# Batch 0's rows loaded first on two queues, the other batches' keys between the direct products, and padded key rows

## The chip, the cores and the metric

The program runs on the 8 cores of one Trainium2 chip. Each core computes 256 of the 2048 output rows and shares nothing with the others while it runs. A core has TensorE (PE, with its weight loads PEld), VectorE (DVE), ScalarE (ACT), GpSimd (POOL) and SyncE (SP), and DMA transfers are issued here from SP's and ACT's queues. The metric is the device time in microseconds of the slowest core.

## The reference

Two layers, each a cross-attention and a mixture of experts on 4 batches of 512 rows of 128. What matters here is the first attention, at whose start the change lies:

```python
def _L0_xattn_ref(query, key, value, Wq, bq, Wk, bk, Wv, bv, Wo, bo):   # 16 heads of 8
    q = (query @ Wq + bq).reshape(B, Nq, 16, 8).transpose(0, 2, 1, 3)
    k = (key @ Wk + bk).reshape(B, Nk, 16, 8).transpose(0, 2, 1, 3)     # Nk = 154
    v = (value @ Wv + bv).reshape(B, Nk, 16, 8).transpose(0, 2, 1, 3)
    attn = softmax(einsum('bhqd,bhkd->bhqk', q, k) * 8 ** -0.5)
    return einsum('bhqk,bhkd->bhqd', attn, v) ... @ Wo + bo

x = x + _L0_xattn_ref(_layernorm(x), ctx, ctx, ...)   # then top-1 experts, a second
x = x + _L0_ffn_ref(_layernorm(x), ...)               # attention, and top-4 experts
```

## The kernel before

Every core computes the first attention for all four batches (its routing needs the whole sequence), its own batch first, as batch 0; everything later only for its own 256 rows. Each engine has its own instruction stream, written out by hand in "beats", and waits on semaphores. Within an engine the order is fixed.

Queries and keys are split into a high and a low fp16 part, and three products of parts stand stacked in 96 partitions: `kst` holds the keys and `qst` the queries. Four heads go into one head group `g`. Their 616 keys lie side by side.

**Batch 0, the direct way.** ACT's queue loads `wkv` (ready signalled by `ld_wkv`), constants (`ld_cf0`), the query weights (`ld_wf0`). SP's queue loads batch 0's context (`ld_c0`), its rows `xs` (`ld_x0`), the other contexts (`ld_ctx`), rows of batches 1 to 3 (`ld_x1` and on). DVE spreads `wkv` into `wk3` (L1178), TensorE multiplies it with the context (L658, four products). ACT copies a high part `kh` (L456), DVE subtracts it (L1184, `kk`) and writes `kst` head by head (L1191). For the queries: DVE takes each row's mean and variance (`stats`, L1152 to L1157), POOL the power -1/2 (L395), DVE normalises (`scaled`, L1164), TensorE transposes (`turn_in`, L678), ACT copies to `lnT0` (`turned`, L479), TensorE makes four direct products with `wq3` (L715), one for each head group. ACT, which has spread the query weights into `wq3` (L460), copies their high parts (`direct_high`, L465). DVE subtracts the first two (`direct_low`, L1200), TensorE and ACT the other two (L895, L470).

**Batches 1 to 3, by way of DRAM.** One product for the keys of all three (L710, 462 columns) is split into `kp` (ACT L497, DVE L1196), written to `k_parts` by three DMAs (L323), each of rows of 462 fp16 numbers, 924 bytes, and read back head by head into `kst` by four DMAs (`stack_keys`, L355). Queries go the same way through `q_parts` (L329, rows of 1024 bytes; L336).

SP's queue holds these DMAs in a fixed order: the ones rows (L315, and L318, which waits for POOL's third memset of `keys`, L408, which waits for `kd_st`, the end of L1191), the three writes of keys, a wait for all of them, the four reads, the queries' first parts of batch 1, and then `load_negated(0)` (L351). This last one brings the negated row maxima (`negm`, L549) into `qst`, and the first score product (L777) waits for it.

**From there on.** TensorE makes products for the row maxima (L763) that DVE reduces (L1209), then scores (L777) that ACT exponentiates (L520), then attended values (L790), job by job, 8 jobs of two head groups. `stay_awake` issues products of zeros (L651) in places where TensorE would have nothing to do; `AWAKE` counts them.

## Time and profile before

| | |
|---|---|
| Median of 3 runs | 156.26 us (155.2 to 156.64) |
| The profiled execution's own time | 156.15 us |
| Its span on the slowest core (core 0) | 153.2 us; the other cores 150.7 to 152.9 us |
| Busy on core 0: PE, DVE, ACT, POOL | 92%, 68%, 56%, 22% |

The span runs from a core's first to its last instruction. The profiled execution's own time is 2.95 us above the longest span. Times in the rows are us from the start of the span of the core named.

### The profile page before, as it was taken

The page shows a single profiled execution, that of the slowest core. Times are in us where ns is not written, and L with a number is a line of the kernel's source. Part 1 is how long each engine was busy: PE and PEld are TensorE (multiplying, and loading weights), DVE is VectorE, ACT ScalarE, POOL GpSimd, SP SyncE. Part 2 cuts the span into 40 slices and gives each one's busy share as a digit, 9 for nine tenths or more (in the row PEclk, how much of TensorE's full clock was granted, in tenths as well). Part 3 has the DMA queues.
Part 4 walks back from the last instruction along what each step waited for, and adds up shares of the span by engine and source line. Part 5 has one row for each costly group of instructions (what it writes and reads, how often), then busy time and mean ns, then how long its engine had stood idle before and what let it go on. Part 6 is the DMA issues. An engine that isn't in the chain of part 4 may idle for free.

```text
span 152.9 us, 2725 instructions; the slowest of 8 cores (150.7 to 153.2 us)
## 1 busy us (share of the span) xinstructions
PE 139.6 (91%) x943; PEld 79.3 (52%) x943; DVE 103.4 (68%) x300; ACT 86.3 (56%) x189; POOL 34.4 (22%) x42
## 2 busy tenths in 40 slices
PE   6899998779898989999799998999999999999892
PEld 1643857233442443444244635233497689977791
DVE  4698779867866866969769742436465586364892
ACT  3359434566666756846567557787130588326920
POOL 5639983973002920001000000000000300001000
PEclk9999999999999999999999999999999999999999
DMA  4861215321394582050220260000000000000001
GB/s 89 185 219 36 69 30 130 84 69 34 81 266 157 151 216 110 0 166 0 62 104 0 51 239 4 4 0 0 0 0 4 0 0 0 4 0 0 2 0 34
DMA packets 7552, 9.95 MB, mean 65 GB/s; under 512 B 2060, under 2 KB 6148, under 8 KB 7412
## 3 DMA queue, kind: packets, MB, share of 16 engines
q1 hardware_dynamic: 6980, 9.33, 21.7%
q10 hardware_dynamic: 560, 0.46, 1.2%
q8 instruction: 7, 0.11, 0.3%
q14 instruction: 5, 0.04, 0.1%
HBM read 8.06 MB, written 1.67 MB: 64 GB/s over the span
## 4 chain that ended last, share of the span: by engine, by line
PE 62%; DMA 14%; DVE 10%; SPq 5%; ACT 3%; issue 3%; POOL 1%; DVEq 0%; ACTq 0%
PE banks L790 13%; PE banks L777 9%; PE banks L763 6%; DMA k_parts<-kp 4%; DMA asked<-negm 4%; DVE mx L1209 3%; PE banks L1092 3%; PE banks L1027 3%; PE banks L1001 3%; PE banks L1121 2%; PE banks L966 2%; SPq L355 2%; DMA wkv<-w_kv 2%; DMA asked<-q_parts 2%; PE banks L828 2%
## 5 line engine op out<-in xcount | busy, mean ns | idle before, releaser
L1209 DVE TENSOR_REDUCE mx<-banks 128x4 f32<-128x616 f32 x64 | 48.7, 795 | 16.9 <-PE banks L763 16.8
L520 ACT ACTIVATE pt<-banks 128x512 f32<-128x512 f32 x80 | 45.2, 593 | 20.1 <-PE banks L777 19.9
L777 PE MATMUL banks<-asked,keys 128*128 128x512 f16 x80 | 29.9, 383 | 1.8 <-DMA asked<-negm 1.1
L763 PE MATMUL banks<-keys,asked 128*128 128x308 f16 x128 | 27.1, 296 | 2.3 <-DVE mx L1209 1.3
L790 PE MATMUL banks<-pt,v 128*32 128x512 f32 x192 | 25.6, 605 | 0.0
L777 PEld LDWEIGHTS banks<-asked,keys 128*128 128x128 f16 x80 | 8.0, 102 | 22.1 <-ACT pt L520 14.9
L434 POOL TENSOR_TENSOR rstd<-ve,consts_f 128x2 f32<-128x2 f32 x3 | 2.2, 720 | 74.1 <-DVE ve L1157 57.9
L763 PEld LDWEIGHTS banks<-keys,asked 128*128 128x128 f16 x128 | 11.6, 100 | 13.0 <-DVE mx L1209 4.0
L403 POOL TENSOR_SCALAR xn<-xs,mv,rstd 128x128 f32<-128x128 f32 x12 | 9.4, 797 | 0.3
L555 ACT ACTIVATE oT<-banks 128x512 f32<-128x512 f32 x8 | 4.8, 597 | 8.1 <-PE banks L790 8.1
L651 PE MATMUL banks<-zeros 128*128 128x512 bf16 x24 | 8.1, 481 | 1.2 <-DVE zeros L1172 1.2
L431 POOL TENSOR_SCALAR xr<-xr,w_first_s 128x2048 f32<-128x2048 f32 x1 | 5.4, 5448 | 13.1 <-DMA xr<-xT 13.1
L695 PEld LDWEIGHTS banks<-wkv,ctx_wide 112*128 112x128 f32 x64 | 7.8, 192 | 0.3
L695 PE MATMUL banks<-wkv,ctx_wide 112*128 112x36 f32 x64 | 7.8, 270 | 0.0
L790 PEld LDWEIGHTS banks<-pt,v 128*32 128x32 f32 x192 | 3.8, 108 | 6.2 <-issue 3.8
L1309 DVE TENSOR_TENSOR mxr<-banks,lnT 128x256 f32<-128x256 f32 x8 | 3.3, 421 | 5.5 <-PE banks L847 5.3
L818 PE MATMUL banks<-consts_f,oT 128*128 128x128 f32 x32 | 4.9, 276 | 0.3 <-ACT oT L555 0.2
L395 POOL TENSOR_TENSOR rstd<-ve,consts_f 128x4 f32<-128x4 f32 x4 | 4.1, 1022 | 4.4 <-DVE ve L1157 4.3
L651 PEld LDWEIGHTS banks<-zeros 128*128 128x128 bf16 x24 | 2.8, 118 | 4.4 <-issue 2.2
L1152 DVE BATCH_NORM_STATS2 st<-xs 128x6 f32<-128x128 f32 x20 | 4.4, 279 | 0.8 <-DMA xs<-x 0.8
L966 PE MATMUL banks<-w_late_s,mxr 128*128 128x128 f32 x32 | 4.9, 288 | 0.0
L1027 PE MATMUL banks<-v,pt 128*128 128x130 f32 (+1 forms) x40 | 4.8, 270 | 0.0
(211 smaller groups left out, 217.9 us busy)
## 6 DMA issues: line engine op xcount, KB each, us to landing
w_late_s<-w_late SPq DMA_DIRECT2D x4, 596.0 KB, 4.6
q_parts<-qp SPq DMA_DIRECT2D x9, 128.0 KB, 2.3
asked<-q_parts SPq DMA_DIRECT2D x6, 192.0 KB, 3.0
xs<-x SPq DMA_DIRECT2D x4, 256.0 KB, 7.9
xr<-xT SPq DMA_DIRECT2D x1, 1024.0 KB, 7.2
consts_b<-const_b SPq DMA_DIRECT2D x1, 608.0 KB
wkv<-w_kv SPq DMA_DIRECT2D x1, 451.5 KB
k_parts<-kp SPq DMA_DIRECT2D x3, 115.5 KB
```

The costliest lines, as they stand in the source:

```text
L403: g.tensor_scalar(xn[:, b, i, :], xs[:, t, :], mv[:, t, 0:1], rstd[:, t:t + 1], ALU.subtract, ALU.mult).then_inc(s["ln_xnp"], 1)
L431: g.tensor_scalar(xr[:], xr[:], bo0c, None, ALU.add).then_inc(s["xr_bias"], 1)
L520: a.activation(pt0[:, t % PT, :], ps[SCORES[t % 2]], ACT.Exp, scale=SCALE0).then_inc(s["a_exp"], 1)
L651: mm(ps[bank], zeros[:, 0:P], zeros[:], start=True, stop=True)
L695: last = mm(ps[VALUES_BANK[b]][:, w * n:(w + 1) * n], ctx_wide[:, b, WINDOW_AT[w]:WINDOW_AT[w] + P], wv0[:, WINDOWS[w][1]], start=True, st ...
L763: last = mm(ps[MAXIMA[t % 2] + r][:, 0:2 * NK], qst[:, b, g, i * P:(i + 1) * P], kst[:, key_at(b, g), r * 2 * NK:(r + 1) * 2 * NK], start= ...
L777: mm(ps[SCORES[t % 2]], kst[:, key_at(b, g), j * P:(j + 1) * P], qst[:, b, g, :], start=True, stop=True).then_inc(s["a_s"], 1)
L790: last = mm(ps[VALUES][c:c + VW, :], v0[:, k // 2, 2 * (k % 2) + g, 2 * ENTRY[j, z]:2 * ENTRY[j, z] + 2] .rearrange("p a w -> p (a w)"), p ...
L818: last = transpose(ps[VALUES][:, q * P:(q + 1) * P], oT[:, k % 2, q * P:(q + 1) * P], ident)
L966: last = mm(ps[6 + q][:, 0:D], mxr[:, e, q * P:(q + 1) * P], weT[:, e, :], start=False, stop=(e == E0 - 1))
L1027: last = mm(ps[g][:, f * (HD1 + 1):(f + w) * (HD1 + 1)].rearrange("p (w d) -> p w d", w=w), pt1[:, i, c * P:(c + 1) * P], v1[:, WINDOW[j]: ...
L1209: v.reduce_max(mx[:, k % 2, :, m % 2, m // 2].rearrange("p (r a) -> p r a", r=2), banks[:, at:at + 2, 0:2 * NK].rearrange("p r (a k) -> p ...
```

## The change

- SP's queue issues half of batch 0's rows (two of four row tiles) first, ahead of the context, and ACT's queue the other half first, ahead of `wkv`. `ld_x0` now counts to 32.
- DVE: batch 0's statistics ahead of `wk3`; then batch 0's `scaled`, then the statistics of batch 1, then the subtraction of keys and `kst`. Between the two `direct_low` the low part of `kp`.
- ACT: `wq3` ahead of the high parts `kh`; the first `direct_high` ahead of the high part of `kp`.
- TensorE: the product for the keys of batches 1 to 3 moves from ahead of the four direct products to between the first and the second. `stay_awake` ahead of the key products of batch 0 goes from 6 to 10, ahead of `turn_in(0)` from 6 to 1.
- Rows of `kp` and `k_parts` get 160 numbers for each batch instead of 154: 960 bytes in all. POOL clears `kp` (a memset more), and no longer waits for `wk3` ahead of its second memset of `keys`.

```diff
 KEYS_BANK = 7
+KP = 160
...
-AWAKE = {"loads": 6, "rows": 6, "first": 1, "rows1": 2, "raw": 1, "weighed": 1,
+AWAKE = {"loads": 10, "rows": 1, "first": 1, "rows1": 2, "raw": 1, "weighed": 1,
...
-    kd = nc.dram_tensor("k_parts", [GH, len(KPART), HD0 * NG0, (B - 1) * NK], F16, kind="Internal").ap()
+    kd = nc.dram_tensor("k_parts", [GH, len(KPART), HD0 * NG0, (B - 1) * KP], F16, kind="Internal").ap()
...
-        kp = sb("kp", [P, 2, (B - 1) * NK], F16)
+        kp = sb("kp", [P, 2, (B - 1) * KP], F16)
+        kp_used = kp[:].rearrange("p t (b k) -> p t b k", k=KP)[:, :, :, 0:NK]
...
+            sp.dma_start(xs[:, 0:QT // 2, :], x[0].rearrange("p (t d) -> p t d", t=QT)[:, 0:QT // 2]).then_inc(s["ld_x0"], 16)
             sp.dma_start(ctx[:, 0:1, :], ctxT[:, 0:1, :]).then_inc(s["ld_c0"], 16)
-            sp.dma_start(xs[:, 0:QT, :], x[0].rearrange("p (t d) -> p t d", t=QT)).then_inc(s["ld_x0"], 16)
...
                 sp.dma_start(kst[HR * a:HR * a + HR, NG0:, a * NK:(a + 1) * NK],
-                             kd[a].rearrange("t (d g) (b k) -> (t d) (g b) k", g=NG0, b=B - 1)).then_inc(s["k_st"], 16)
+                             kd[a].rearrange("t (d g) (b k) -> (t d) (g b) k", g=NG0, b=B - 1)[:, :, 0:NK])\
+                    .then_inc(s["k_st"], 16)
...
             g.memset(keys[:, 0:own_keys].bitcast(U32), 0).then_inc(s["kst_zero"], 1)
+            g.memset(kp[:].rearrange("p t n -> p (t n)").bitcast(U32), 0).then_inc(s["kp_zero"], 1)
             g.memset(ctx_wide[:, :, 0:PAD_L], 0.0)
             g.memset(ctx_wide[:, :, PAD_L + NK:], 0.0).then_inc(s["ctx_pad"], 1)
-            pool.wait_ge(s["wk3"], len(KPART))
             g.memset(keys[:, own_keys:half_keys].bitcast(U32), 0).then_inc(s["kst_zero"], 1)
...
+            act.dma_start(xs[:, QT // 2:QT, :], x[0].rearrange("p (t d) -> p t d", t=QT)[:, QT // 2:])\
+                .then_inc(s["ld_x0"], 16)
             act.dma_start(wkv[:], w_kv).then_inc(s["ld_wkv"], 16)
...
+            act.wait_ge(s["ld_wf0"], 16)
+            for t in range(len(QPART)):
+                a.activation(wq3[:].rearrange("p (n t d) -> p n t d", t=len(QPART), d=HD0)[:, :, t],
+                             wq0.rearrange("p (n d) -> p n d", d=HD0), ACT.Copy).then_inc(s["wq3"], 1)
             act.wait_ge(s["ld_cf0"], 16)
             for n in range(2):
                 act.wait_ge(s["kd_ps"], n + 1)
                 a.activation(kh[:, 2 * n:2 * n + 2, :].rearrange("p g k -> p (g k)"), ps[2 + n][0:KR, 0:2 * NK],
                              ACT.Copy, scale=lowk[0:KR]).then_inc(s["kd_hi"], 1)
-            act.wait_ge(s["ld_wf0"], 16)
-            for t in range(len(QPART)):
-                a.activation(wq3[:].rearrange("p (n t d) -> p n t d", t=len(QPART), d=HD0)[:, :, t],
-                             wq0.rearrange("p (n d) -> p n d", d=HD0), ACT.Copy).then_inc(s["wq3"], 1)
...
             turned(0)
+            direct_high(0)
+            act.wait_ge(s["kp_zero"], 1)
             act.wait_ge(s["k0_ps"], 1)
-            a.activation(kp[:, 0, :], ps[KEYS_BANK][:, 0:(B - 1) * NK], ACT.Copy).then_inc(s["k0_hi"], 1)
-            direct_high(0)
+            a.activation(kp_used[:, 0], ps[KEYS_BANK][:, 0:(B - 1) * NK].rearrange("p (b k) -> p b k", k=NK), ACT.Copy)\
+                .then_inc(s["k0_hi"], 1)
             direct_high(1)
...
             turn_in(0)
-            pe.wait_ge(s["ld_ctx"], 16)
-            mm(ps[KEYS_BANK][:, 0:(B - 1) * NK].rearrange("p (b k) -> p b k", b=B - 1), wkv[:, 0:D], ctx[:, 1:, :],
-               start=True, stop=True).then_inc(s["k0_ps"], 1)
             pe.wait_ge(s["ln_T0"], 1)
             pe.wait_ge(s["wq3"], len(QPART))
             for g in range(NG0):
+                if g == 1:
+                    pe.wait_ge(s["ld_ctx"], 16)
+                    mm(ps[KEYS_BANK][:, 0:(B - 1) * NK].rearrange("p (b k) -> p b k", b=B - 1), wkv[:, 0:D],
+                       ctx[:, 1:, :], start=True, stop=True).then_inc(s["k0_ps"], 1)
                 mm(ps[DIRECT_BANK[g]][0:KR, :], wq3[:, g * KR:(g + 1) * KR], lnT0[:, 0, :], start=True, stop=True)\
                     .then_inc(s["qd_ps"], 1)
...
             v.memset(zeros[:], 0.0).then_inc(s["zeros"], 1)
             v.memset(asked[KR:, 0:NG0 * NQ // 2].bitcast(U32), 0).then_inc(s["qst_zero"], 1)
             v.memset(v0[:, 0].rearrange("p g e w -> p (g e w)").bitcast(U32), 0).then_inc(s["v0_zero"], 1)
+            dve.wait_ge(s["ld_x0"], 32)
+            stats(0, 0, QT, 0)
             dve.wait_ge(s["ld_wkv"], 16)
             wk = wkv[:, 0:D].rearrange("c (n g) -> c g n", g=NG0)
             for t in range(len(KPART)):
                 v.tensor_copy(wk3[:].rearrange("c (g a t d) -> c g a t d", g=NG0, a=GH, t=len(KPART))[:, :, :, t],
                               wk.rearrange("c g (a d) -> c g a d", a=GH)).then_inc(s["wk3"], 1)
-            dve.wait_ge(s["ld_x0"], 16)
-            stats(0, 0, QT, 0)
+            scaled(0, 0, QT, 0)
+            dve.wait_ge(s["ld_x1"], 16)
+            stats(0, QT, QT, 1)
             for n in range(2):
                 dve.wait_ge(s["kd_hi"], n + 1)
                 tt(kk[:, 2 * n:2 * n + 2, :].rearrange("p g k -> p (g k)"), ps[2 + n][0:KR, 0:2 * NK],
                    kh[:, 2 * n:2 * n + 2, :].rearrange("p g k -> p (g k)"), ALU.subtract).then_inc(s["kd_lo"], 1)
             dve.wait_ge(s["ld_cf0"], 16)
-            scaled(0, 0, QT, 0)
             dve.wait_ge(s["kd_lo"], 2)
             dve.wait_ge(s["kst_zero"], 1)
             for a in range(GH):
                 ts(kst[0:KR, 0:NG0, a * NK:(a + 1) * NK], kk[:], head[0:KR, a:a + 1], None, ALU.mult)\
                     .then_inc(s["kd_st"], 1)
-            dve.wait_ge(s["ld_x1"], 16)
-            stats(0, QT, QT, 1)
-            dve.wait_ge(s["k0_hi"], 1)
-            tt(kp[:, 1, :], ps[KEYS_BANK][:, 0:(B - 1) * NK], kp[:, 0, :], ALU.subtract).then_inc(s["k0_lo"], 1)
             dve.wait_ge(s["ld_wf0"], 16)
-            for g in range(DIRECT_LOW):
+
+            def direct_low(g):
                 dve.wait_ge(s["qd_hi"], g + 1)
                 stt(qst[0:KR, 0, g, :], ps[DIRECT_BANK[g]][0:KR, :], bqg[0:KR, g:g + 1], qh[:, g, :],
                     ALU.add, ALU.subtract).then_inc(s["qd_lo"], 1)
+
+            direct_low(0)
+            dve.wait_ge(s["k0_hi"], 1)
+            tt(kp_used[:, 1], ps[KEYS_BANK][:, 0:(B - 1) * NK].rearrange("p (b k) -> p b k", k=NK), kp_used[:, 0],
+               ALU.subtract).then_inc(s["k0_lo"], 1)
+            direct_low(1)
```

## Rows read from the trace of the kernel before

**Rows 1.** All cores: span in us and mean granted clock.

```profile
core 0: 153.2 us, clock 0.989
...
core 6: 150.9 us, clock 1.000
```

**Rows 2.** Chain of waits of core 0: start us, length us, what.

```profile
14.29 6.46 DMA k_parts<-kp
...
26.45 2.02 DMA asked<-negm
```

**Rows 3.** Timeline of core 0, opening: start, length, engine, line [idle before].

```profile
5.92 0.87 DVE L1152 BATCH_NORM_STATS2 st<-xs 128x6 f32<-128x128 f32 x4 [1.67 <-DMA xs<-x]
6.12 1.16 ACT L456 ACTIVATE kh<-banks,consts_f 96x308 f16<-96x308 f32 x2 [1.88 <-DMA consts_f<-const_f]
...
7.56 1.01 POOL L395 TENSOR_TENSOR rstd<-ve,consts_f 128x4 f32<-128x4 f32 x1 [1.55 <-DVE ve L1157]
...
7.85 0.71 ACT L460 ACTIVATE wq<-w_first_s 128x128 f32<-128x128 f32 x3 [0.56 <-DMA w_first_s<-w_first]
...
10.37 0.60 ACT L479 ACTIVATE lnT<-banks 128x512 f32<-128x512 f32 x1 [1.81 <-PE banks L678]
...
11.14 3.60 PE L715 MATMUL banks<-lnT,wq 128*96 128x512 f32 x8
```

**Rows 4.** Timeline of core 0, first score product.

```profile
28.52 0.61 PE L777 MATMUL banks<-asked,keys 128*128 128x512 f16 x1 [0.67 <-DMA asked<-negm]
```

**Rows 5.** Timeline of core 6, TensorE alone.

```profile
10.12 3.67 PE L715 MATMUL banks<-lnT,wq 128*96 128x512 f32 x8
```

**Rows 6.** Timeline of core 6, all engines.

```profile
23.84 0.71 SPq L351 DMA_DIRECT2D asked<-negm  x1
...
26.93 0.38 PE L777 MATMUL banks<-asked,keys 128*128 128x512 f16 x1
```

**Rows 7.** DMA issues of core 0: KB each, median us to landing.

```profile
q_parts<-qp SPq DMA_DIRECT2D x9, 128.0 KB, 2.4
...
consts_f<-const_f ACTq DMA_DIRECT2D x1, 69.0 KB, 4.9
w_first_s<-w_first ACTq DMA_DIRECT2D x1, 68.5 KB, 6.2
```

**Rows 8.** DMA issues of core 6 from 1.60 to 2.05 us.

```profile
w_first_s<-w_first ACTq DMA_DIRECT2D x1, 68.5 KB, 7.2
```

**Rows 9.** Chain of waits of core 5, opening.

```profile
9.69 0.78 PE banks L710 x2
```

**Rows 10.** Timeline of core 0, key copy and high parts on ScalarE.

```profile
11.34 0.56 ACT L497 ACTIVATE kp<-banks 128x462 f16<-128x462 f32 x1 [0.37 <-PE banks L710]
...
13.94 1.61 ACT L465 ACTIVATE qh<-banks,w_first_s,consts_f 96x512 f16<-96x512 f32 x2
```

**Rows 11.** DMA issues of core 0 from 2.05 to 2.40 us (batch 1's rows).

```profile
xs<-x SPq DMA_DIRECT2D x1, 256.0 KB, 7.2
```

**Rows 12.** Timeline of core 0, key stack, GpSimd and SyncE's queue.

```profile
9.72 1.24 DVE L1191 TENSOR_SCALAR keys<-kk,consts_f 96x616 f16<-96x616 f16 x4
...
11.02 1.70 POOL L408 MEMSET keys<- 128x1920 uint32 x1 [2.45 <-DVE keys L1191]
...
13.95 3.13 POOL L403 TENSOR_SCALAR xn<-xs,mv,rstd 128x128 f32<-128x128 f32 x4
...
17.97 0.49 PEld L678 LDWEIGHTS banks<-consts_f,xn 128*128 128x128 f32 x4
...
20.77 3.27 SPq L355 DMA_DIRECT2D keys<-k_parts  x4
```

**Rows 13.** Core 0: stage, length; busy of PE, PEld, DVE, ACT, POOL; PEclk, DMA.

```profile
28.00:30.00 2.00, 1.48 (x5) 0.72 (x6) 1.06 (x3) 0.60 (x1) 2.00 (x3) 0.50 0.24 66
30.00:32.00 2.00, 1.84 (x7) 0.46 (x5) 1.86 (x6) 1.55 (x3) 1.27 (x7) 0.73 0.66 194
```

**Rows 14.** A stage of core 7, the same columns.

```profile
8.00:10.00 2.00, 0.96 (x5) 0.70 (x6) 1.49 (x7) 0.45 (x3) 0.44 (x1) 1.00 0.93 313
```

More of the change, by code:

```diff
@@ L285, in build @@
             "kd_ps kd_hi kd_lo kd_st qd_ps qd_hi qd_lo "
-            "zeros kst_zero qst_zero qst_zero_late v0_zero v0_zero_late kones_late k1_zero ctx_pad pads ln_xnp "
+            "zeros kst_zero kp_zero qst_zero qst_zero_late v0_zero v0_zero_late kones_late k1_zero ctx_pad pads ln_xnp "
             "k0_ps k0_hi k0_lo k_wr k_st kones_st q0_ps q0_hi q0_lo q_wr "
```

## The prediction

> **What bounds the kernel now.** I read the view of all cores first: core 0 is the slowest at 153.2 us, core 6 ends at 150.9 [rows 1]. Both have the same instructions, so a wait that core 6 escapes is worth up to 2.3 us. Then the chain of waits of core 0: from 14.29 us on it is no engine but a DMA, the three writes of `k_parts`, whose last takes 6.46 us to land. SyncE's queue, its four key reads, and the negated maxima follow, until these land at 26.45 + 2.02 = 28.47 [rows 2]. Then the timeline of core 0's opening, where everything begins with loads: batch 0's rows are there at 5.92, the constants at 6.12, the query weights at 7.85, and the direct products (L715) start at 11.14 [rows 3]. I call that moment t0, since what follows keeps its distance from it. The first score product (L777) starts at 28.52, 17.38 after t0, and waits for the negated maxima [rows 4].
>
> Core 6 shows the same stretch without the late queue. Its t0 is 10.12 [rows 5]; there SyncE issues the negated maxima at 23.84, 13.72 after t0 (core 0: 15.31, from [rows 2, 3]), and the first score starts at 26.93, 16.81 after t0, with no DMA wait beside it [rows 6]. From t0 to the end core 6 takes 150.9 - 10.12 = 140.8 us and core 0 takes 153.2 - 11.14 = 142.1. So the end is made of two things: when t0 comes, and whether SyncE's queue is late (1.3 us on core 0).
>
> **The change, part A: t0.** Loading rows first brings batch 0's rows in before 5.92. What they need next does not come sooner: L395 uses a constant that comes with the 69 KB on ACT's queue, there at 6.12 now [rows 3], and these now stand behind half of the rows. Between 6.1 and 6.6, L395 ends at some 7.6, and from its end to `lnT0` it was 10.37 - 8.57 = 1.8 us [rows 3]. So the rows' own chain would let ACT start `lnT0` at about 9.4.
>
> ACT gets there later. Its order is now query weights, `wq3`, `kh`, `lnT0`, and all of it waits for the query weights. Now `kh` runs at 6.12, in the wait for them. Afterwards t0 is their landing + 0.71 + 1.16 + 0.60 + 0.17 (from the end of L479 at 10.97 to 11.14) + 0.05 for a gap = landing + 2.7 [rows 3]. The landing has two bounds. The bytes ahead of it on both queues together hardly change, so 7.85 can stay; or 128 KB more on its own queue delay it by up to 1.0 us, which is how much later it is on core 6 than on core 0 (7.2 against 6.2 from issue to landing) [rows 7, 8]. I take 8.2, nearer to the first, since the bytes in front only change queues. Then t0 is 10.9 on core 0 (10.55 to 11.55), against 11.14: **-0.24**. That the statistics come first on DVE gains nothing, hidden behind ACT; without that cover it would be worth (8.2 + 1.9) - 9.4 = 0.7 us.
>
> **Part B: keys between the direct products.** The keys' product took 0.78 us of the chain on core 5, ahead of t0, where it shared its time with ACT's copy of `lnT0` [rows 9]. Now it stands between the first and second direct product, after t0, and all row maxima come behind the fourth: **+0.8**. ACT's copy of the keys (0.56) fits between the first high part and the second, since the second now waits for its product 0.78 longer; the last high part ends at 13.94 + 1.61 = 15.55 now, 4.41 after t0, and then at about 5.2 [rows 10]. If the copy did not fit, 0.25 more.
>
> **Part C: SyncE's queue.** Two things change, against each other. First, DVE writes `kst` later: it now waits for batch 1's rows, which land at 2.11 + 7.2 = 9.3 [rows 11], then 1.5 us of statistics (5.92 to 7.41 for batch 0, the end being 0.15 ahead of L395 at 7.56 [rows 3]), two subtractions (0.9, an estimate from ACT's 1.16 for the same tiles), and L1191 with 1.24 [rows 3, 12]. That ends at 12.9 instead of 10.96. POOL's third memset follows with 1.70, ending at 14.7 instead of 12.7 [rows 12], SyncE waits for it, and the last key write is issued at 14.29 + 2.0 = 16.3 [rows 2]. Second, how long do 960-byte rows take to land? Bounds: 6.46 us as now, or 2.4, the median of the queries' writes, which have 1024-byte rows and 128 KB against 115 [rows 2, 7]. 960 is nearest to the latter, and I take 2.4 to 3.0. So they land at 18.7 to 19.3 instead of 20.75, and the four reads (3.27) end at 22.0 to 22.6 [rows 12]. Counted from t0 + 0.8 (parts A and B) that is 10.3 to 10.9, earlier than the 13.72 at which core 6 issues its negated maxima. The queue is then as little in the way as on core 6: 142.1 becomes 140.8, **-1.3**.
>
> The rest costs nothing I can find. POOL's batch 1 rows (L403) ended at 13.95 + 3.13 = 17.08, 0.89 ahead of their transposes at 17.97 [rows 12]; both move, POOL by 2.0 and TensorE by 0.6, so the cover is gone and 0 to 0.5 us of stall is inside my range. The extra memset of `kp` runs while POOL waits for statistics. A memset freed of a wait ends earlier and nobody waits for it.
>
> **Sum.** Core 0: -0.24 + 0.8 - 1.3 = -0.74. The profiled execution took 156.15 us, 2.95 above its span, and is 0.11 below the median of the runs, 156.26; so core 0 alone would give 155.4. But it need not be the slowest any more. A core where the query weights land as late as on core 6 (8.86 + 0.35 = 9.2) gets t0 = 11.9 and ends at 11.9 + 0.8 + 140.8 = 153.5, which is 156.45. The slowest of eight lies between: **155.9 us**, no change that a measurement of this kernel can tell (about 1%, 1.6 us). With the landing at its two ends this case reaches from 155.0 to 157.0.
>
> **Rivals.** *Faster: the query weights are there in time.* If they land by 7.3, ACT has done `wq3` and `kh` when the transposes are ready, t0 is set by the rows' chain, at 9.1 + 0.60 + 0.17 = 9.85 with constants at 6.1, and the sum is -1.3 + 0.8 - 1.3 = -1.8: **154.3**. For it: ACT has fewer waits than it seems if loads of 1 KB rows share the queues better. Against it: no core shown has the weights before 7.85 [rows 3, 8].
>
> *Slower: TensorE's clock.* Core 0's granted clock was 0.50 from 28 to 30 us and 0.73 on average from 30 to 32 [rows 13], that is 1.2 GHz of 2.4, right after TensorE had stood waiting for the negated maxima [rows 4]; that lost 2 x 0.5 + 2 x 0.27 = 1.5 us of full-speed work. The change takes five of six products of zeros away ahead of `turn_in(0)`, and by part A the direct products start hardly sooner: TensorE has little but four transposes in between. If the clock falls there, the direct products and the keys' product, which bound that stretch, run at half speed: 155.9 + 1.5 = **157.4**. It decides from the point where that gap is as poor as the one ahead of 28 us, and one core of eight is enough. Against it: core 7 was busy 0.96 of the 2 us from 8 to 10 and kept 1.00 [rows 14].
>
> *Slower: the padding does nothing.* If the writes still take 6.46 us they land at 22.8, the reads end at 26.0, the negated maxima go out 2.4 later as now (26.45 - 24.04) and land at 30.5, while the score would be due at 10.9 + 0.8 + 16.81 = 28.5 [rows 2, 6, 12]: 155.4 + 2.0 = **157.4**, since POOL's memset is later. The trace says that 924-byte rows are slow and 1024-byte rows are not, but not why. The Trainium skill, page "DMA: Bandwidth & Descriptors", section Specifications, puts the size below which a transfer falls off line rate at 512 B; by that rule 924 and 960 bytes are alike, the padding gives nothing, and the time is this rival's 157.4. The trace does not bear the rule out as the whole story, since 924 bytes are above 512 and the writes are slow.
>
> **How the numbers follow.** Chances: forecast 0.42, faster rival 0.23, clock 0.22, padding 0.13. The predicted time is the forecast's 155.9. Within 1% of 156.26 means 154.7 to 157.8. The faster rival lies below 154.7 for the most part (0.21) and the forecast has 0.02 there: 0.23. Of the two slower rivals (0.35) half passes 157.8 when it meets a core with late weights: 0.17. The remaining 0.60 is within 1%. Eight times in ten the time should lie between 154.0, where the faster rival and its 0.3 us lie, and 158.0, the slower rivals plus 0.6 us for a core with late weights.
>
> **What would show it.** In the profile of the changed kernel: L460 (wherever it then stands) waits for the query weights until about 8.2, and `kh` follows it; if the transposes end that wait instead, part A is wrong to the good. L715 starts near 10.9 and has a gap of 0.8 between its first and second product. The writes of `k_parts` land within 3 us of the last issue, or the padding rival holds. The first score has no DMA wait and starts 17.6 after t0. The granted clock between 8 and 15 us is 1.00 on every core, or the clock rival holds. The prediction is wrong as a whole if t0 moves by over 1 us either way, since all later work hangs on it.

## The result, and the profile after

The changed kernel is slower: 159.16 us median (158.23 to 159.90) against 155.94 (155.20 to 156.64; a fourth run has moved it from 156.26) for the kernel before, a ratio of 1.020 with a 95% interval of 1.016 to 1.024. The forecast was 155.9 and its range ended at 158.0. The profiled execution took 159.16 us, 2.96 above its longest span. In some executions of any of these kernels some cores run longer than usual: ratios, here and below, leave these out (times are medians of all), and where the profiled execution was such a one, only steps from one moment to another are read from it.

Four cores of the kernel after, span and mean granted clock (answers to [rows 1]):

```profile
core 0: 154.5 us, clock 1.000
core 1: 156.2 us, clock 1.000
core 2: 156.2 us, clock 0.978
core 3: 155.4 us, clock 0.978
```

The other four ended at 154.7 to 156.0 us. No core escapes, and yet core 0's records show no loss of clock. I take the two kinds apart. First the queue, in the chain of waits of core 2 of the kernel after (start, length, what; answers to [rows 2]):

```profile
12.96 1.71 POOL keys L411
...
16.25 6.20 DMA k_parts<-kp
...
28.20 2.05 DMA asked<-negm
30.24 0.05 issue
30.29 0.61 PE banks L785
```

The same chain as core 0's before, 2 us later: DVE's key stack ends at 12.9, POOL's memset follows, the last key write goes out at 16.25 and takes 6.20 us with its 960-byte rows. The negated maxima land at 30.25. TensorE's timeline of that core shows the wait (answer to [rows 4]):

```profile
30.29 0.61 PE L785 MATMUL banks<-asked,keys 128*128 128x512 f16 x1 [2.28 <-DMA asked<-negm]
```

Second, t0 and the clock. The opening of core 0 of the kernel after, timeline (answers to [rows 3]):

```profile
3.43 0.87 DVE L1160 BATCH_NORM_STATS2 st<-xs 128x6 f32<-128x128 f32 x4 [0.20 <-DMA xs<-x]
...
7.35 1.01 POOL L398 TENSOR_TENSOR rstd<-ve,consts_f 128x4 f32<-128x4 f32 x1 [2.71 <-DMA consts_f<-const_f]
...
8.58 0.71 ACT L460 ACTIVATE wq<-w_first_s 128x128 f32<-128x128 f32 x3 [3.87 <-DMA w_first_s<-w_first]
...
10.63 1.10 PE L723 MATMUL banks<-lnT,wq 128*96 128x512 f32 x2 [0.74 <-ACT lnT L484]
11.57 0.94 PE L721 MATMUL banks<-ctx_wide,wkv 112*128 112x462 f32 x2
12.35 2.74 PE L723 MATMUL banks<-lnT,wq 128*96 128x512 f32 x6
14.92 0.43 PE L771 MATMUL banks<-keys,asked 128*128 128x308 f16 x2
```

The statistics start 2.5 us sooner, and POOL, which needs them and the constants, then waits 2.7 us for the constants. From t0 to the first row-maximum product (L771) it is 4.29 us here; before, it was 3.43 on this core and 3.51 or 3.52 on the others. On core 3 of the kernel after the same stretch takes 6.75:

```profile
11.09 2.02 PE L723 MATMUL banks<-lnT,wq 128*96 128x512 f32 x2 [0.72 <-ACT lnT L484]
12.90 1.75 PE L721 MATMUL banks<-ctx_wide,wkv 112*128 112x462 f32 x2
14.45 3.56 PE L723 MATMUL banks<-lnT,wq 128*96 128x512 f32 x6
17.84 0.43 PE L771 MATMUL banks<-keys,asked 128*128 128x308 f16 x2
```

The stages of core 3 say why (columns as in [rows 13]): TensorE did 0.08 us of work between 8.0 and 9.3, and the granted clock then stood at 0.50 (1.2 GHz of 2.4) until 16.1.

```profile
8.00:9.30 1.30, 0.08 (x1) 0.11 (x1) 0.57 (x3) 0.25 (x2) 0.69 (x1) 0.98 0.92 331
9.30:11.10 1.80, 1.08 (x5) 0.60 (x5) 1.73 (x12) 1.74 (x6) 0.00 (x0) 0.50 0.26 93
11.10:16.10 5.00, 5.00 (x6) 1.91 (x7) 3.54 (x9) 1.33 (x2) 2.67 (x2) 0.50 0.00 1
16.10:18.00 1.90, 1.90 (x7) 0.69 (x5) 0.75 (x1) 1.64 (x3) 1.80 (x3) 1.00 0.24 51
```

Five cores (1, 3, 4, 5, 7) have 5.98 to 7.30 us there; on four of them the granted clock falls to 0.50, while core 1's records show no fall. Cores 2 and 6, whose clock held there, have 0.50 later, from 28.7 in core 2's wait for the queue and from 30.3 on core 6, and are 125.9 and 125.3 us from the first score to the end, the others 124.1 to 124.5.

The step from the first maximum to the first score tells which of the two sets the end on a core. On cores 1, 3, 4 and 7 it is 13.29 us, as short as on any core before (13.30 on cores 1 and 6); their slow products alone hold them. On cores 0, 2 and 6, which reach the first maximum in 4.29, it is 15.1 to 15.5: they wait for the queue. Cores 1 and 2, one of either kind, end last, both at 156.2.

Read from the eight timelines, as means over the cores, the loss adds up. t0: 10.49 before, 10.99 after. From t0 to the first maximum: 3.50, 5.79. From there to the first score: 13.69, 14.10. From the first score to the end: 124.53, 124.59. Sum of the differences 0.50 + 2.29 + 0.41 + 0.06 = 3.26 us; the medians differ by 3.22, the longest spans by 3.0. So on the mean nearly all of it is in when the first score starts, and the largest part of it before the first maximum.

### The profile page after: what moved, and what is told of

The parts are those of the page before. It is cut to its first block, busy times and chain, and to the rows that moved or that the text cites. A ratio compares the mean times of both kernels' runs of the same rounds, so it can differ in the third digit from the quotient of the medians.

```text
span 156.2 us, 2723 instructions; the slowest of 8 cores (154.5 to 156.2 us)
## 1 busy us (share of the span) xinstructions
PE 140.4 (90%) x940; PEld 79.1 (51%) x942; DVE 103.4 (66%) x300; ACT 86.2 (55%) x189; POOL 34.7 (22%) x43
## 4 chain that ended last, share of the span: by engine, by line
PE 62%; DMA 9%; DVE 8%; SPq 4%; ACT 3%; issue 3%; POOL 1%; DVEq 0%; ACTq 0%
PE banks L798 13%; PE banks L785 11%; PE banks L771 7%; DMA asked<-negm 5%; DMA k_parts<-kp 4%; DVE mx L1222 3%; PE banks L1100 3%; PE banks L1035 3%; PE banks L1009 3%; SPq L357 3%; PE banks L1129 2%; PE banks L974 2%; PE banks L836 2%; PE banks L826 2%; PE banks L658 1%
## 5 line engine op out<-in xcount | busy, mean ns | idle before, releaser
L785 PE MATMUL banks<-asked,keys 128*128 128x512 f16 x80 | 31.1, 401 | 3.4 <-DMA asked<-negm 2.9
L771 PE MATMUL banks<-keys,asked 128*128 128x308 f16 x128 | 27.8, 303 | 1.2 <-DVE mx L1222 1.1
L771 PEld LDWEIGHTS banks<-keys,asked 128*128 128x128 f16 x128 | 12.0, 102 | 12.0 <-DVE mx L1222 3.5
L658 PE MATMUL banks<-zeros 128*128 128x512 bf16 x21 | 7.0, 481 | 1.2 <-DVE zeros L1180 1.2
L685 PE MATMUL banks<-consts_f,xn 128*128 128x128 f32 x16 | 3.4, 316 | 1.8 <-DVE xn L1172 1.2
```

The costliest lines, as they stand in the source:

```text
L658: mm(ps[bank], zeros[:, 0:P], zeros[:], start=True, stop=True)
L771: last = mm(ps[MAXIMA[t % 2] + r][:, 0:2 * NK], qst[:, b, g, i * P:(i + 1) * P], kst[:, key_at(b, g), r * 2 * NK:(r + 1) * 2 * NK], start= ...
L785: mm(ps[SCORES[t % 2]], kst[:, key_at(b, g), j * P:(j + 1) * P], qst[:, b, g, :], start=True, stop=True).then_inc(s["a_s"], 1)
```

## The experiments

Time is the median; "low" is the number of cores whose first maximum comes over 5 us after t0. t0, the step to the first maximum and the first score are means of eight cores in the profiled execution, in us. t0 differs by some 0.4 us between executions of one kernel (`y1_before_cols`, run again as `v4_cols`, has 9.94 and 10.31).

| run | made from | edit | time | ratio to before (95%) | t0 | to max. | score | low |
|---|---|---|---|---|---|---|---|---|
| x3_nopad | after | no padding | 159.69 | 1.023 (1.014-1.033) | 11.23 | 5.95 | 31.07 | 6 |
| x1_parts | after | layout by part | 159.11 | 1.019 (1.012-1.025) | 10.99 | 5.39 | 30.26 | 5 |
| x4_before_parts | before | layout by part | 156.41 | 0.999 (0.995-1.004) | 10.48 | 3.51 | 27.88 | 0 |
| y1_before_cols | before | layout in many blocks | 155.53 | 0.995 (0.991-1.000) | 9.94 | 3.51 | 26.74 | 0 |
| v4_cols | before | the same again | 155.65 | 0.996 (0.993-0.999) | 10.31 | 3.50 | 27.13 | 0 |
| y2_after_cols | after | layout in many blocks | 158.93 | 1.020 (1.016-1.024) | – | 5.48 | – | 5 |
| x2_awake | after | six products of zeros | 158.86 | 1.018 (1.009-1.026) | 10.99 | 4.53 | 29.91 | 1 |
| y3_cols_awake | after | both | 158.11 | 1.011 (1.008-1.015) | – | 4.50 | – | 1 |
| z2_cols_awake_keysfirst | after | both, keys' product first | 156.84 | 1.004 (0.999-1.010) | – | 3.93 | – | 1 |
| z3_before_rows | before | products of zeros as after (10 and 1) | 156.23 | 1.001 (0.997-1.005) | 10.38 | 3.57 | 27.70 | 0 |
| v3_before_keys | before | keys between | 156.56 | 1.004 (1.002-1.007) | 10.58 | 5.12 | 29.02 | 4 |
| w2_keys_rows | before | keys between, zeros as after | 157.84 | 1.014 (1.009-1.019) | 10.46 | 5.45 | 29.25 | 5 |
| v1_loads | before | loads | 157.50 | 1.008 (1.004-1.011) | 11.70 | 3.59 | 29.25 | 0 |
| w1_orders | before | orders of the engines | 158.95 | 1.019 (1.012-1.026) | 13.25 | 3.50 | 31.10 | 0 |
| v2_after_oldloads | after | loads as before | 159.44 | 1.020 (1.017-1.024) | 10.52 | 5.53 | 30.03 | 5 |
| y4_order | after | orders of ACT, DVE as before | 159.64 | 1.023 (1.020-1.026) | 11.12 | 6.02 | 30.46 | 6 |
| z4_cols_x0 | before | many blocks, rows first on SP | 156.52 | 1.001 (0.996-1.005) | – | 3.49 | – | 0 |

My theory was that two waits hold the end, each enough to hide the other: SyncE's queue, with key writes that stay slow, and the direct products at half clock. The rivals were each of them alone.

**Does the padding do anything?** `KP = 160` becomes `KP = NK`, 924-byte rows again.

> The changed kernel with key rows of 924 bytes as before (the padding alone undone). If row length is nothing to the speed of these writes: the last write lands 5.8 to 6.4 us after its issue as with 960 bytes, and the time is within 0.5 us of 159.2. If the padding does help a little that is hidden, the writes take over 6.8 us and the time is above 159.6.

From the last write's issue to the first read it took 6.32 us on the mean of the cores (16.73 to 23.05), with padding 6.18 (16.91 to 23.09). The padding does nothing that shows in these writes of 4 blocks or in the time.

**Why are the key writes slow?** The DMA views of core 0 while only key writes run: mean busy share of the 16 DMA engines in tenths, 40 slices. The kernel before, from 16.3 to 19.3 us:

```profile
DMA  2222323222223222223223133132232311221411
```

The kernel after, from 18.7 to 21.7 us:

```profile
DMA  1222222322222322223223222223223223223211
```

A quarter of the engines' time, with 924 bytes and with 960. The destination `kd[:, t]` is 4 blocks (one for each head of a group) of 32 rows. So I laid `k_parts` out by part, and each write became 128 rows in one piece (the code is cut to what changes):

```diff
-    kd = ... [GH, len(KPART), HD0 * NG0, (B - 1) * KP]
+    kd = ... [len(KPART), GH, HD0 * NG0, (B - 1) * KP]
-                sp.dma_start(kd[:, t], kp[:, part, :])...
+                sp.dma_start(kd[t].rearrange("a r n -> (a r) n"), kp[:, part, :])...
-      kd[a].rearrange("t (d g) (b k) -> (t d) (g b) k", ...)[:, :, 0:NK]
+      kd[:, a].rearrange("t (d g) (b k) -> t d (g b) k", ...)[:, :, :, 0:NK]
```

> The changed kernel with k_parts laid out by part, so that each of its three writes fills 128 rows in one piece (before and after: 4 blocks of 32 rows, moved by 4 of 16 DMA engines). The reads then have 3 blocks of 8 rows for each head. Queue theory (the late negated maxima set the end on the cores whose clock holds): the last write lands within 3 us of its issue instead of 6.2, the negated maxima go out at 25.5 us or earlier instead of 28.2, the first score has no DMA wait on cores 0, 1, 2 and 6, and the time falls by 1 to 2 us, to about 157.5. Clock theory (TensorE at half clock in the direct products of cores 3, 4, 5 and 7 sets the end): first score on these cores stays at about 31, time within 0.5 us of 159.2. If the layout is not what makes the writes slow, they still take 6 us and nothing moves; if the reads become slow with 3 blocks, they take over 3 us each and the time is longer.

> The kernel before with the layout by part alone. Queue theory: the last write lands within 3 us of its issue instead of 6.46, the first score waits for no DMA on any core, at 16.8 us after the first direct product, and the time falls by about 1.3 us, from 156.0 to 154.7. If writes are not slow from their 4 blocks, or the queue was not in the way before, the time is within 0.4 us of 156.0. If the reads with 3 blocks take over 2 us longer than now, the time is longer than 156.0.

Writes of core 0 in x1_parts, 16.6 to 19.6 us, full at first:

```profile
DMA  9853699994398997242321221106000000000000
```

Its reads, which now have 3 blocks, 20 to 26 us:

```profile
DMA  0000000001111111122222222222222222222222
```

The writes land in 3.4 us on the mean (16.24 to 19.64), and what is won goes to the reads: on 3 blocks they keep about a fifth of the engines busy, and the negated maxima go out at 27.57 instead of 28.32. The time does not move in either kernel. For blocks on both sides the rows had to come out of TensorE in another order, by one copy of the keys' weights on ACT while it waits (cut in the same way; the keys' product then reads `wkc`):

```diff
+            a.activation(wkc.rearrange("c (d a g) -> c d a g", a=GH, g=NG0),
+                         wkv[:, 0:D].rearrange("c (a d g) -> c d a g", a=GH, g=NG0), ACT.Copy)...
-    kd = ... [GH, len(KPART), HD0 * NG0, (B - 1) * NK]
+    kd = ... [len(KPART), HD0, GH, NG0, (B - 1) * NK]
-                sp.dma_start(kd[:, t], kp[:, part, :])...
+                sp.dma_start(kd[t].rearrange("d a g n -> (d a g) n"), kp[:, part, :])...
-      kd[a].rearrange("t (d g) (b k) -> (t d) (g b) k", g=NG0, b=B - 1)
+      kd[:, :, a].rearrange("t d g (b k) -> (t d) (g b) k", b=B - 1)
```

> The kernel before with k_parts laid out so that both its writes and its reads are described in many blocks: each write is 128 rows in one piece, each read 24 rows as before. For that the keys' columns are put in another order by one copy of ACT (0.3 us, an estimate, in its wait ahead of 5.9 us). Theory of the blocks (a transfer runs on as many engines as the outer dimension of its description has blocks): the writes land within 3 us of the last issue, as in the kernel with the layout by part, and the four reads again follow each other in 3.3 us, so the key reads start at about 17.7, the negated maxima go out at 24.0 or earlier, the first score waits for no DMA on any core and starts 16.8 us after the first direct product (core 0 had 17.4); time 154.7 to 155.5 against 156.1. If the queue was not in the way on the slowest cores, no change, 156.1.

> The kernel before with k_parts in many blocks again, in more rounds, as the version to keep: ratio to before 0.990 to 0.999, about 155.3, every core's first score 16.8 us after its first direct product. If the first result (0.995) was chance: 1.000 within 0.003.

SyncE's queue of core 0 in y1_before_cols (rows of 924 bytes), timeline:

```profile
12.61 1.33 SPq L324 DMA_DIRECT2D k_parts<-kp  x3
17.48 1.68 SPq L356 DMA_DIRECT2D keys<-k_parts  x4
22.80 1.26 SPq L330 DMA_DIRECT2D q_parts<-qp  x2
24.18 0.74 SPq L352 DMA_DIRECT2D asked<-negm  x1
```

The last write, issued at 13.49, has landed by 17.48: 4.0 us (4.6 on the mean of the cores), not the 3 I expected, but 2.5 fewer than in [rows 2]. All eight first scores start 16.80 or 16.81 us after t0 (before: 16.81 to 17.61, 17.19 on the mean). The version is faster than the kernel before by 0.5% (0.0 to 0.9) and, run again, by 0.4% (0.1 to 0.7), and it beats both kernels.

Writes of the same core, 14 to 17.4 us:

```profile
DMA  8999539997423123122222351100000000000000
```

The Trainium skill, page "DMA: Bandwidth & Descriptors", section "Why a DMA increments its semaphore by 16 and not by 1", says that a transfer is split over the largest number of engines, at most 16, that divides the outermost size of both its sides. The trace agrees: writes of 4 blocks kept about a quarter of the engines' time, reads of 3 about a fifth, and 128 rows gave shares of 0.8 and more in most of the first ten slices. That is the rule I should have weighed in place of the 512 bytes of its section Specifications. That section's rule agreed with x3_nopad (924 and 960 alike) but doesn't explain why the writes were slow.

**The clock.** `"rows": 1` becomes `"rows": 6` in the changed kernel; then the layout in many blocks, alone and with it.

> The changed kernel with six products of zeros ahead of batch 0's transposes instead of one. Clock theory: the granted clock is 1.00 from 8 to 17 us on all cores, the row maxima's first product comes 3.5 to 4.5 us after the first direct product everywhere (with the low clock up to 7.3), and the first score at about 30.2 to 30.7 on all cores; the time falls by about 0.7 us to 158.5, since the queue (negated maxima issued at 28.0 to 28.9) holds the rest. If the clock alone were the cause, the time would return to 156.5 or below. Queue theory alone: the clock changes and the time stays within 0.4 of 159.2. If the clock does not depend on these products, low stretches remain between 8 and 17 us.

> The changed kernel with the same layout of k_parts as in the run before this one, 960-byte rows kept. Queue theory: the key reads start at about 19.7, the negated maxima go out at about 25.0 instead of 28.2, and the first score waits for no DMA; where the clock holds (some cores) it starts 17.6 us after the first direct product, at 28.3; time 158 or below, held there by the cores at half clock (t0 + 7.3 to the first maximum instead of 3.5 to 4.3). Clock theory alone: within 0.5 of 159.2, as the cores with the low clock do not move.

> The changed kernel with that layout and with six products of zeros ahead of the transposes instead of one. If the queue and the clock together are the loss: 156.0 to 156.8, as the prediction had it with both gone (first direct product at 10.4 to 11.8, first score 17.6 after it, no DMA wait). Each alone left 159.1 and 158.9 (layout with slow reads; products of zeros), so a sum that is more than its parts shows two waits of which the later one counts. If something else makes the kernel slow, above 157.5.

Core 2 of x2_awake, TensorE's timeline: six products of zeros ahead of the transposes, direct products as fast as on core 0 above, then the queue.

```profile
7.28 1.46 PE L658 MATMUL banks<-zeros 128*128 128x512 bf16 x6
...
10.39 1.10 PE L723 MATMUL banks<-lnT,wq 128*96 128x512 f32 x2 [1.22 <-ACT lnT L484]
11.33 0.94 PE L721 MATMUL banks<-ctx_wide,wkv 112*128 112x462 f32 x2
12.11 2.74 PE L723 MATMUL banks<-lnT,wq 128*96 128x512 f32 x6
14.68 0.43 PE L771 MATMUL banks<-keys,asked 128*128 128x308 f16 x2
...
28.76 0.39 PE L785 MATMUL banks<-asked,keys 128*128 128x512 f16 x1 [0.62 <-DMA asked<-negm]
```

With the products of zeros seven cores have their first maximum by 4.52 us after t0 (my expectation said all). Alone they win 0.3 us, inside the uncertainty, since the negated maxima still go out at 27.84; the layout alone wins nothing (ratio 1.020 as without it), although its writes land in 3.2 us, since on five cores the first maximum is still late; the two together bring the ratio from 1.020 to 1.011, and without the queue a core at full clock starts its first score 17.58 us after t0, as forecast (17.6). Two waits in parallel: neither rival alone is right. But 158.1 is above the 156.0 to 156.8 that I expected, so more than these two was lost.

**What held the clock in the kernel before?** First its products of zeros (six ahead of batch 0's keys and six ahead of the transposes become ten and one, as in the changed kernel), then the place of the keys' product, then both.

> The kernel before with the products of zeros of the changed kernel alone (ten ahead of the keys of batch 0, one ahead of the transposes). Clock theory: with five products fewer the granted clock falls to 0.50 on three or more cores between 9 and 17 us, the first maximum comes 5 us or more after t0 there instead of 3.51, and the time rises by 1 to 2 us to 157.0 to 158.0. If the keys' product ahead of the direct ones is enough to hold the clock: no low stretch before 17 us, time within 0.4 of 156.

> The kernel before with the keys' product of batches 1 to 3 between the first and second direct product (and its copy and its subtraction behind those of the first), the rest as before, six products of zeros ahead of the transposes. Own cost: first maximum 4.29 us after t0 instead of 3.51 on every core. The key writes go out about 0.8 to 1.0 us later (14.6 instead of 13.7), and since the queue was already in the way the first score moves by that: time 156.9 to 157.3. If the place ahead of the direct products was keeping the clock up: low stretches between 9 and 17 us on two or more cores, and 157.5 or more. If TensorE was waiting there anyway, t0 comes 0.3 us or more earlier and the time is 156.5 or below.

> The kernel before with the keys' product between the direct products and with the changed kernel's products of zeros (one ahead of the transposes). Alone, the first gave low clock ahead of 17 us on four cores and 156.6, the second on two cores and 156.2. If each cover replaces the other, the two together are worse than their sum: low clock on five or more cores, 157.5 or more, the low stretches 6.8 us instead of 3.4. If they simply add: 156.6 to 157.

With one product of zeros ahead of the transposes the kernel before loses no time, though its clock does not hold everywhere. On two cores it falls; stages of z3_before_rows, core 0:

```profile
9.60:11.60 2.00, 2.00 (x5) 0.96 (x5) 2.00 (x9) 0.60 (x1) 0.64 (x1) 0.50 0.15 50
11.60:15.30 3.70, 3.70 (x9) 1.36 (x8) 2.83 (x9) 2.81 (x5) 3.48 (x4) 0.92 0.11 24
```

The keys' product ahead of t0 runs in the low stretch there (t0 is 11.61 and 11.54 on these two cores, 9.50 to 10.53 on the others), the direct products behind it mostly do not, and the first maximum comes 3.73 and 3.77 after t0, 3.51 on the other six. With the product between them, first maxima come 4.29 us after t0 on four cores, its own 0.78, and 5.85 to 5.98 on the other four, at a low clock. Stages of v3_before_keys, core 5:

```profile
8.00:11.00 3.00, 1.16 (x5) 0.71 (x6) 2.49 (x10) 0.60 (x1) 0.56 (x2) 1.00 0.58 180
11.00:14.00 3.00, 3.00 (x5) 1.18 (x6) 2.38 (x10) 1.19 (x2) 2.78 (x3) 0.62 0.03 11
14.00:17.00 3.00, 3.00 (x8) 1.03 (x6) 1.39 (x2) 1.79 (x4) 3.00 (x4) 0.81 0.17 44
```

The same stages of its core 0, which has the same t0 (10.86, core 5 10.84) and whose clock held:

```profile
8.00:11.00 3.00, 2.31 (x9) 1.18 (x7) 2.97 (x15) 0.79 (x2) 0.93 (x1) 1.00 0.65 216
11.00:14.00 3.00, 3.00 (x8) 1.27 (x9) 1.87 (x7) 1.69 (x3) 2.78 (x4) 1.00 0.08 22
```

TensorE was busy 1.16 of the 3 us ahead on one, 2.31 on the other. Both edits together cost 1.4% (interval 0.9 to 1.9), against 0.4% (0.2 to 0.7) and 0.1% (-0.3 to 0.5). So the product in its old place made good for the missing zeros, while the six zeros did so for the moved product on four cores of eight only; the costs do not seem to add, though the intervals leave little room for saying so.

**The place of the product, in the changed kernel.** y3_cols_awake with the keys' product ahead of the direct ones again.

> The run with the layout in many blocks and six products of zeros (158.1), and beside them the keys' product of batches 1 to 3 ahead of the direct products again; of the change the loads, the orders of ACT and DVE and the padding are left. If the place of the product costs its own 0.78 us on the way to the row maxima: first maximum 3.5 us after t0 (4.29 there), first score 16.8 after t0 on all cores whose clock holds, and a time of 156.5 to 157.4. If TensorE's time there is hidden by later waits: first score stays at 17.6 after t0 and the time at 158.1.

It wins 1.3 us on the median (ratio 1.011 to 1.004); 0.78 is the product's own, and what the rest is was not separated. On cores 3, 4, 6 and 7, whose clock held, the first score starts 16.86 to 16.99 us after t0. The loads, the orders, the padding and the four more products of zeros ahead of batch 0's keys are left, and the time is still 1.2 above that of the kernel before with the same layout (155.65).

**Loads and orders.** The loads alone ran twice: z1_loads gave a ratio of 1.016 (1.006 to 1.026, three executions; its profile is of a fourth that took 337 us and is not read), v1_loads, the same kernel with more executions, 1.008 (1.004 to 1.011).

> The kernel before with the loads of the changed kernel alone: half of batch 0's rows first on either queue; orders of the engines as before. Theory that the loads themselves put t0 (the first direct product) off: the weights of the keys come behind rows, so the statistics, behind the weights' copies on DVE, start at about 5.5 as before or later, batch 0's keys on ACT at 7.0 or later instead of 5.9, the query weights land at about 8.6 instead of 7.9, and t0 is 10.9 to 11.3 on the mean of the cores instead of 10.5; time 156.4 to 157.0 against 156. Rival, that the order of the engines costs it: t0 10.5 or earlier here, and the time is 156.0 or below.

> The kernel before with the loads of the changed kernel alone, once more: the first try gave 158.0, 157.9 and 159.4 without a usable profile. If the loads put t0 off: batch 0's keys on ACT at 6.8 to 8 us (before: 5.9), query weights at 8.6 (before: 8.1), t0 at 11.0 to 11.6 on the mean of the cores (before: 10.5), first maximum 3.5 us after it where the clock holds. A time of 158 then needs more than these 0.5 to 1.1 us: a low granted clock between 9 and 17 us on some cores. If t0 is 10.5 and the clock holds, the loss is somewhere later and neither theory has it.

In short, the queues' order (not the code itself):

```diff
-  sp:  ctx[batch 0], xs[batch 0], ctx[1:], ...      act: wkv, constants, query weights
+  sp:  xs[batch 0, first half], ctx[batch 0], ...   act: xs[batch 0, second half], wkv, constants, ...
```

Core 2 of v1_loads, timeline:

```profile
5.43 0.63 DVE L1180 COPY wk<-wkv 112x128 f32<-112x128 f32 x3 [2.21 <-DMA wkv<-w_kv]
...
8.56 0.92 ACT L458 ACTIVATE kh<-banks,consts_f 96x308 f16<-96x308 f32 x2 [3.85 <-DMA consts_f<-const_f]
8.61 1.01 POOL L395 TENSOR_TENSOR rstd<-ve,consts_f 128x4 f32<-128x4 f32 x1 [0.78 <-DMA consts_f<-const_f]
```

The rows are there, and everything else waits for what now stands behind them: the constants are first used at 8.56 (6.07 on this core before), the keys' weights at 5.43. t0 is 11.70 on the mean, 1.2 later than before, and the time 1.2 longer (ratio 1.008). Not all of that is waiting for loads: on six cores t0 is 10.95 to 11.56 (11.31 on their mean, 0.8 later), on cores 2 and 5 it is 12.87 and 12.86, and there TensorE's products ahead of t0 take longer too (six of zeros 2.33 and 2.77 us, against 1.46 on core 0; core 2's granted clock is 0.50 from 9 to 13). In the changed kernel as a whole the loads do not show in the time:

> The changed kernel with the loads of the kernel before; orders of the engines, keys between the direct products, padding and one product of zeros stay. If the loads are a large part of the loss by themselves: t0 back to 10.5 or earlier on the mean of the cores, first score at 30.3 instead of 30.9 or earlier, time at or below 158.2. If the clock and the queue hold the end anyway: within 0.4 of 159.2, with the clock low on three or more cores and the negated maxima at about 28.

> The changed kernel with the orders of ACT (keys of batch 0 ahead of the query weights) and DVE (weights and batch 0's keys ahead of batch 1's statistics) as before; loads, keys between the direct products, padding and one product of zeros stay. Queue theory: kst is written about 2 us sooner (10 to 11 us instead of 12 to 13), POOL's third memset with it, the last key write goes out at about 15.0 (then set by the keys' product) instead of 16.8, the negated maxima at 26.5 to 27.0 instead of 28.2, and the time falls by about 1 us, to 158.2. Clock theory: low stretches between 9 and 17 us stay and the time is within 0.4 of 159.2.

With the loads of before t0 is back at 10.52, 0.5 sooner, and the time is 159.4: first maxima come over 5 us after t0 on five cores. With the orders of before they do on six, and the time is 159.6. The queue is less late there (negated maxima at 27.43 and 27.49 against 28.32), which doesn't show in the time either. y4_order says more than it was made for: on all its cores the first score follows the first maximum by 13.28 to 13.47 us, so the queue holds none of them up, and the ratio is 1.023 by what lies ahead of the first maximum. x2_awake is the other half: early first maxima on seven cores, 13.6 to 14.9 us from there to the first score, and 1.018.

> The kernel before with the orders of ACT, DVE and POOL of the changed kernel alone (batch 0's statistics first and batch 1's ahead of batch 0's keys on DVE, query weights ahead of batch 0's keys on ACT). Queue theory: kst is written at 11.5 us instead of 9.1, POOL's third memset and the last key write 2.5 us later (16.4 against 13.7), the negated maxima go out at 27.2 instead of 25.4 and the first score starts with them, 18.5 to 19.5 after the first direct product; time 157.0 to 157.8. If the queue has slack there: time within 0.4 of 156.

The orders alone reach the whole loss, and by a way I had not named: of the 3.4 us by which the first score is later on the mean, t0 has 2.8. Core 0 of w1_orders:

```profile
6.46 0.63 DVE L1179 COPY wk<-wkv 112x128 f32<-112x128 f32 x3
...
7.82 1.12 DVE L1163 TENSOR_SCALAR xn<-xs,mv,rstd 128x128 f32<-128x128 f32 x4 [0.72 <-POOL rstd L394]
...
9.37 2.76 PE L650 MATMUL banks<-zeros 128*128 128x512 bf16 x6
...
11.93 1.06 PE L677 MATMUL banks<-consts_f,xn 128*128 128x128 f32 x4
```

DVE does the statistics first, so the keys of batch 0 reach TensorE late, and the six products of zeros, which in the kernel before fill a wait, now stand in front of transposes whose rows have been ready since 8.94: t0 is 13.25 on the mean. They also take 2.76 us here, against 1.46 on core 2 of x2_awake, and TensorE had been idle 3.32 us before batch 0's keys; core 0's records show a clock of 1.00 all the same. The queue is late as expected (last key write 16.85, negated maxima 28.51). In the changed kernel, where the rows are loaded first and the keys' weights are spread sooner (from 4.83 on core 0, against 6.46 here), six products of zeros do not put t0 off: x2_awake has 10.99 with six, the changed kernel 10.99 with one. So dropping five of them gained nothing and let the first maxima be late on five cores instead of one.

**A further version.** y1_before_cols with batch 0's rows ahead of its context on SyncE's queue.

> The kernel before with k_parts in many blocks (155.5) and batch 0's rows, whole, ahead of batch 0's context on SyncE's queue; ACT's queue is left alone. In the run with the layout t0 came 4.95 us after the first statistics on every core but one or two, so rows that are there sooner should bring t0 sooner by as much: statistics at about 4.4 instead of 4.9, t0 at 9.5 instead of 9.9, time about 155.1. If the context's landing later holds batch 0's keys up, or the rows only share the same rate, t0 stays at 9.9 or is later, and the time 155.5 or above.

No gain: 156.52, ratio 1.001 (0.996 to 1.005), where the same kernel without it has 0.995 and 0.996. Putting the rows first on a queue made neither this kernel nor v1_loads faster.

## Why the prediction was wrong, by its own steps

- **The bound** ("the end is made of two things: when t0 comes, and whether SyncE's queue is late"): incomplete. What follows the first score did keep its length (124.53 and 124.59 us on the mean; 124.0 to 125.1 before and 124.1 to 125.9 after, the longest where the clock fell behind the queue). But the step from t0 to the first maximum, taken as fixed but for part B, went from 3.50 to 5.79 and is the largest part of the loss.
- **Part A, on core 0**: the order of ACT's waits was as predicted, and t0 at 10.63 (forecast 10.9) is near by luck: the weights came at 8.58 instead of 8.2, and from there to t0 it took 2.05 us instead of 2.7 (ACT started `wq3`, `kh` and `lnT0` at 8.58, 9.20 and 10.00). The constants were sized wrong: 7.35 on core 0 instead of 6.1 to 6.6. On the mean of the cores t0 is 0.5 later and not 0.24 earlier, about what the changed loads cost there (v2_after_oldloads: 10.52, against 10.99).
- **Part B**: +0.8 forecast, and the product's own 0.78 measured on every core with full clock. What it left out is that this product, in its old place, kept the direct products out of a low stretch (z3_before_rows against w2_keys_rows).
- **Part C, first half**: last key write forecast at 16.3, measured 16.25 to 17.76; right on the early cores, 0.6 short on the mean (16.91).
- **Part C, second half, is the first step that failed**: "960 is nearest to the latter, and I take 2.4 to 3.0". It took 6.2. I compared row lengths, and the difference to the queries' writes was the number of blocks, 4 against 16. The -1.3 of the sum became a later queue. The term was also too large: I took it from the whole distance of core 0 to core 6, while the layout in many blocks brings the first score, counted from t0, forward by 0.57 on core 0 and 0.4 on the mean, and the time by 0.4 to 0.5%.
- **The second step that failed is the clock, which the sum put at nothing** on the strength of core 7's busy stretch [rows 14]; that stretch had the keys' product and the six products of zeros still in their place. In the kernel after, the direct products are slow on five cores, and the step to the first maximum is 1.5 us longer on the mean of all eight than part B made it. y2_after_cols shows that the first step was not the whole: its key writes land in 3.2 us, nearly as forecast, and its ratio is still 1.020, with late first maxima on five cores.
- **The padding rival** (0.13) had the mechanism and the times: landing 22.8 (core 2: 22.45), maxima landed 30.5 (30.25), end 157.4. Core 0, which kept its clock, ends at 154.5, which with the 2.96 would be 157.5.
- **The clock rival** (0.22) also came true, on four cores in the records, and at 2.3 us for these (6.63 on their mean against 4.29), not 1.5.
- **How the numbers followed**: I gave the rivals as alternatives, and no case in which two come together. In one kernel they did, on different cores: core 1 is last by its slow products, core 2 by the queue and the low clock that follows its wait, and the kernel took 159.2. The range ended at 158.0 for that reason.

What stays open: why the clock falls on some cores and not on others under the same instructions; why some cores' records show full clock over products that take as long as those at 0.50 (core 1 of the kernel after, core 0 of w1_orders); what the 1.2 us left in z2_cols_awake_keysfirst are made of; and whether 960-byte rows help once the writes have 128 blocks, as they took 3.2 to 3.7 us then and 924-byte rows 4.2 to 4.9, in kernels that differ in more than that.

## What to carry to other kernels

When a transfer is slow, count the blocks of its outermost dimension on both sides and look at the DMA share while it runs alone, before its row length is blamed; a layout that repairs the write can break the read. Before a filler product is moved or dropped, ask what else fills the same stretch: here the zeros could go while the keys' product stood behind them, and no longer once it had moved. When two waits end side by side, undoing one shows nothing; undo both before either is cleared, and price rivals that can come together as a case of their own.

## What the runs showed of the hardware that was not expected

Three key writes in 4 blocks, 384 rows in all, took 6.2 to 6.6 us from the last issue to landing (means of the cores) with about a quarter of the DMA engines' time busy, with 924 and 960 bytes alike, and 3.2 to 4.9 us in 128-row pieces. Loads put first on both queues delayed those behind them by more than I had worked out from the bytes moved ahead of them: the 69 KB of constants took 5.8 us from issue to landing in the kernel after, 4.2 before, on the mean of eight cores. And the granted clock fell to 0.50 in a wait for a DMA (core 2 of the kernel after, from 28.7 to beyond 33), so a late queue cost time behind its wait too: 125.9 us from the first score to the end against 124.1 to 124.5 on cores without that fall.
